# A fused attention and routed-expert kernel: per-tile transfers, another order of the row maxima, and attention's gate folded into the output weights

### What does this kernel compute?

```python
# B=8, S=512, D=256, 16 heads of 16, 8 experts, F=1024
mod = (silu(c) @ wmod).reshape(8, 6, 1, 256)
sa, ca, ga, sb, cb, gb = (mod[:, i] for i in range(6))
ga = (2*(ga >= 0) - 1) * maximum(abs(ga), 0.25)         # gb the same
h = layernorm(x) * (1 + ca) + sa
Q, K, V = h @ Wq.T + bq, h @ Wk.T + bk, h @ Wv.T + bv    # rotary on Q and K
w = softmax(where(causal, Q K^T / 4, -1e9))
x = x + ga * ((w @ V) @ Wo.T + bo)
h = layernorm(x) * (1 + cb) + sb
route = argmax(softmax(h @ switch_w + switch_b))         # one expert per token
x = x + gb * p_max * (gelu(h @ w1[e] + b1[e]) @ w2[e] + b2[e])
```

### Which lines change?

The gate `ga` was multiplied onto each output projection by VectorE. Now GpSimd multiplies it into a copy of Wo for each batch (two operations of 128x256 elements in the third and fourth unit of a batch), and VectorE adds the product straight from PSUM to the row. The shots of the maxima go by query tile 2, 2, 1, 3, 3, 0 in place of 3, 3, 2, 2, 1, 0, and TensorE waits for the tiles of queries and keys that a shot needs, not for all four; the copy of the last keys of a batch moves from the end of one unit to the first shot of the next, as in the other units. Transfers of x, of the result rows and of the gate rows go by tiles of 128 tokens. In the tail five normalisations move from VectorE to ScalarE, in two operations each, and one transpose moves behind the output projections.

```diff
-MAX_SHOTS = [(QT - 1 - blk, first, n) for blk, first, n in shots(lambda blk: P * (QT - blk))]
+MAX_SHOTS = [(qt, first, n) for want in (2, 1, 3, 0)
+             for qt, first, n in [(QT - 1 - blk, first, n) for blk, first, n in shots(lambda blk: P * (QT - blk))] if qt == want]
...
-                if s == 0 and g == 0:
-                    pe.wait_ge(qt_kept, V + QT)
-                    pe.wait_ge(kt_kept, V + QT)
+                if g == 0:
+                    pe.wait_ge(qt_kept, V + qt + 1)
+                    pe.wait_ge(kt_kept, V + qt + 1)
...
             for U in range(NU):
-                for m in (2 * U, 2 * U + 1):
-                    if m + 2 < 2 * NU:
-                        load_piece(m + 2)
-                    store_piece(m)
-                if U % 4 == 1 and U // 4 + 3 < B:
-                    load_xs(U // 4 + 3)
-                if U % 4 == 2:
-                    spread_gate(U // 4)
-                if U % 4 == 0 and U >= 8:
-                    b = U // 4 - 2
-                    store_rows(b)
-                    load_mods(b + 2)
-                    load_xr(b + 2)
+                if 2 * U + 2 < 2 * NU:
+                    load_piece(2 * U + 2)
+                store_piece(2 * U)
+                if U >= STORE_LAG:
+                    store_rows(U - STORE_LAG)
+                if U + 3 * QT + 1 < NT:
+                    load_xs(U + 3 * QT + 1)
+                if 2 * U + 3 < 2 * NU:
+                    load_piece(2 * U + 3)
+                store_piece(2 * U + 1)
+                spread_gate(U)
+                if 2 * QT <= U + 1 < NT:
+                    load_xr(U + 1)
...
+            def gate_weights(b, k):
+
+                if k == 0:
+                    pool.wait_ge(wt_kept, 4)
+                    pool.wait_ge(gate_loaded[b % 2], 16 * (b // 2 + 1))
+                    ge(pool, o_ps, QT * (b - 1))
+                nc.gpsimd.tensor_tensor(wo_gated[:, b % 2, k, :], w_o[:, k, :], mod_rows[:, b % 2, 0, :], ALU.mult).then_inc(wo_scaled, 1)
...
                 clear_future(U, 0)
+                if U % QT >= QT - KC:
+                    gate_weights(U // QT, U % QT - QT + KC)
                 if T < NT:
                     rotate(T)
...
             def project_out(X, ps):
+                par, t = place(X)
+                if t == 0:
+                    pe.wait_ge(wo_scaled, KC * (X // QT + 1))
                 pe.wait_ge(att_kept, X + 1)
                 o = ps[:, KC * P:KC * P + D]
                 for k in range(KC):
-                    last = mm(o, att_t[:, X % QT, k, :], w_o[:, k, :], start=(k == 0), stop=(k == KC - 1), skip_group_check=True)
+                    last = mm(o, att_t[:, X % QT, k, :], wo_gated[:, par, k, :], start=(k == 0), stop=(k == KC - 1), skip_group_check=True)
...
                     if s == 0 and U:
-                        if U - 1 + LEAD < NT and U % G != G - 1:
+                        if U - 1 + LEAD < NT:
                             keep_kt(U - 1 + LEAD, ps_a[:, :])
                         keep_u(U - 1)
...
-                if T < NT and V % G == G - 1:
-                    keep_kt(T, ps_a[:, :])
...
+            def row_hat(Y):
+                par, t = place(Y)
+                at, h = Y % 2, rows[:, par, t, 0:D]
+                act.wait_ge(shift_found, Y - first + 2)
+                ge(act, rows_stored[Y % 2], tile_stores(Y - 2 * QT))
+                nc.scalar.activation(h, rows[:, par, t, D:2 * D], ACT.Identity, bias=row_shift[:, at:at + 1]).then_inc(centred, 1)
+                act.wait_ge(centred, Y - first + 2)
+                act.wait_ge(row_rs, Y + 1)
+                nc.scalar.activation(h, h, ACT.Copy, scale=row_rstd[:, at:at + 1]).then_inc(hat_done, 1)
...
-                nc.vector.tensor_tensor(gated[:, :], ps[:, KC * P:KC * P + D], mod_rows[:, par, 0, :], ALU.mult).then_inc(gated_done, 1)
-                dve.wait_ge(gated_done, X + 1)
                 x1 = rows[:, par, t, D:2 * D]
-                nc.vector.tensor_tensor(x1, x1, gated[:, :], ALU.add).then_inc(x1_done, 1)
+                nc.vector.tensor_tensor(x1, ps[:, KC * P:KC * P + D], x1, ALU.add).then_inc(x1_done, 1)
```

More of the change, by code:

```diff
@@ L40 @@
 LAG = 7
+STORE_LAG = 6
 WARM = 56
@@ L68, in ge, with tile_loads, loaded_by, tile_stores @@
     eng.wait_ge(sem, count)
+def tile_loads(X):
+    return 16 if X < 2 * QT else 16 * ((X - 2 * QT) // 2 + 2)
+def loaded_by(X):
+    return X // QT if X < 2 * QT else X % 2
+def tile_stores(X):
+    return 16 * (X // 2 + 1)
 def build(nc, x, wq, bq, wk, bk, wv, bv, wo, bo, switch_w, switch_b, w1, b1, w2, b2, c, wmod,
@@ L121, in attention_part @@
         row_rstd = sb("row_rstd", [P, 2])
+        row_shift = sb("row_shift", [P, 2])
         h_tr = sb("h_tr", [P, QT, KC, P])
@@ L146, in attention_part @@
         halves = sb("halves", [P, 2, 2 * PIECE], F16)
-        gated = sb("gated", [P, D])
+        wo_gated = sb("wo_gated", [P, 2, KC, D])
         w_qkv = sb("w_qkv", [P, KC, 3 * D])
@@ L205, in attention_part @@
         xr_loaded = [sem("xr_loaded0"), sem("xr_loaded1")]
-        const_loaded, bv_spread, const_ps, const_added, const_kept = (sem("const_loaded"), sem("bv_spread"), sem("const_ps"),
+        gate_loaded = [sem("gate_loaded0"), sem("gate_loaded1")]
+        const_loaded, const_ps, const_added, const_kept = (sem("const_loaded"), sem("const_ps"),
                                                                      sem("const_added"), sem("const_kept"))
@@ L209, in attention_part @@
         rows_stored = [sem("rows_stored0"), sem("rows_stored1")]
-        sw_loaded, sw_b_loaded, sw_cleared = sem("sw_loaded"), sem("sw_b_loaded"), sem("sw_cleared")
+        sw_loaded, sw_cleared = sem("sw_loaded"), sem("sw_cleared")
         row_stats, row_mv_done, row_var, row_rs = sem("row_stats"), sem("row_mv_done"), sem("row_var"), sem("row_rs")
         hat_done, scaled_done, h_done = sem("hat_done"), sem("scaled_done"), sem("h_done")
+        shift_found, centred = sem("row_shift_found"), sem("row_centred")
         htr_ps, htr_kept = sem("htr_ps"), sem("htr_kept")
@@ L238, in attention_part @@
         recip_done, att_done = sem("recip_done"), sem("att_done")
-        o_ps, gated_done, x1_done = sem("o_ps"), sem("gated_done"), sem("x1_done")
+        o_ps, wo_scaled, x1_done = sem("o_ps"), sem("wo_scaled"), sem("x1_done")
         block = ctx.enter_context(nc.Block())
@@ L274, in _ @@
             sp.dma_start(sw[:, :, 0:E], switch_w.rearrange("(c p) e -> p c e", p=P)).then_inc(sw_loaded, 16)
-            sp.dma_start(sw_b[:, :], switch_b.partition_broadcast(P)).then_inc(sw_b_loaded, 16)
+            sp.dma_start(sw_b[:, :], switch_b.partition_broadcast(P)).then_inc(sw_loaded, 16)
             sp.wait_ge(bias_split, 3)
@@ L282, in _, with load_gate @@
                 sp.dma_start(rows[:, b, :, D:2 * D], x_v[b]).then_inc(xr_loaded[b], 16)
+            def load_gate(b):
+                sp.dma_start(mod_rows[:, b % 2, 0:4:3, :], mods_dram[1:5:3, b, :].partition_broadcast(P)).then_inc(gate_loaded[b % 2], 16)
             def load_mods(b):
[L286 to L307, removed]
+                sp.dma_start(mod_rows[:, b % 2, 1:3, :], mods_dram[2:4, b, :].partition_broadcast(P)).then_inc(mods_loaded[b % 2], 16)
@@ new lines, in load_xs, with store_rows @@
+            def load_xs(T):
+                par, t = place(T)
+                sp.wait_ge(xhat_done, T - 2 * QT + 1)
+                sp.wait_ge(xs_loaded[T % 2], tile_loads(T) - 16)
+                sp.dma_start(xs[:, par, t, :], x_v[T // QT][:, t, :]).then_inc(xs_loaded[T % 2], 16)
+            def store_rows(X):
+                par, t = place(X)
+                sp.wait_ge(x1_done, X + 1)
+                sp.wait_ge(h_done, X + 1)
+                ge(sp, rows_stored[X % 2], tile_stores(X - 2))
+                sp.dma_start(rows_v[X // QT][:, t, :], rows[:, par, t, :]).then_inc(rows_stored[X % 2], 16)
@@ new lines, in load_xr, with spread_gate @@
+            def load_xr(X):
+                par, t = place(X)
+                sp.wait_ge(rows_stored[X % 2], tile_stores(X - 2 * QT))
+                sp.wait_ge(xr_loaded[X % 2], tile_loads(X) - 16)
+                sp.dma_start(rows[:, par, t, D:2 * D], x_v[X // QT][:, t, :]).then_inc(xr_loaded[X % 2], 16)
+            def spread_gate(X):
+                sp.dma_start(row_dram[X * P:(X + 1) * P, AT_GATE:AT_GATE + D],
+                             mods_dram[0, X // QT, :].partition_broadcast(P)).then_inc(gate_rows_saved, 16)
@@ L323, in _ @@
                 load_piece(m)
-            load_xs(2)
+            for T in range(2 * QT, 3 * QT + 1):
+                load_xs(T)
             sp.wait_ge(mods_kept, 1)
@@ L329, in _ @@
             for b in range(2):
+                load_gate(b)
                 load_mods(b)
             for U in range(NU):
-                for m in (2 * U, 2 * U + 1):
-                    if m + 2 < 2 * NU:
-                        load_piece(m + 2)
-                    store_piece(m)
```

(86 more changed lines are left out.)

### Where does the old version spend its time?

How to read it: one execution, slowest core, us unless ns; L and a number is a source line. 1 busy time by engine, 2 the same in 40 slices (tenths; PEclk the granted TensorE clock), 3 DMA queues, 4 the chain that set the end, 5 groups by cost and what they waited for, 6 DMA issues and landing times. The chain is left out here.

```text
span 806.6 us, 20744 instructions
## 1 busy us (share of the span) xinstructions
PE 710.1 (88%) x7310; PEld 437.0 (54%) x7310; DVE 625.2 (78%) x1270; ACT 499.4 (62%) x991; POOL 441.3 (55%) x561
## 2 busy tenths in 40 slices
PE   6868889999999899899899786764999999999993
PEld 5533444555445455454454443343777777777772
DVE  4777878989999899899898774368577777777674
ACT  1326878878888788787888885432444444444441
POOL 4313555877877678677687676632233443434321
PEclk8998999999999999999999998876999999999997
DMA  8003242334526427325334545358356564423000
GB/s 263 30 1 105 82 108 77 105 106 128 171 70 155 156 83 182 108 89 175 83 101 158 111 138 139 66 187 340 102 178 186 163 192 138 143 74 92 25 20 0
DMA packets 59889, 97.46 MB, mean 121 GB/s; under 512 B 6932, under 2 KB 40845, under 8 KB 59280
## 3 DMA queue, kind: packets, MB, share of 16 engines
q1 hardware_dynamic: 54800, 79.35, 33.7%
q0 software_dynamic: 4992, 16.79, 6.7%
HBM read 69.47 MB, written 34.51 MB: 129 GB/s over the span
## 5 line engine op out<-in xcount | busy, mean ns | idle before, releaser
L1049 DVE TENSOR_REDUCE row_max<-ps_max 128x2 f32<-128x1024 f32 (+2 forms) x192 | 199.9, 1041 | 37.6 <-PE ps_max L604 37.3
L874 ACT ACTIVATE prob<-ps_sc 128x1024 f32<-128x1024 f32 (+1 forms) x192 | 169.3, 882 | 60.1 <-PE ps_sc L631 55.5
L1410 PE MATMUL ps_h<-tok_t,w_all 128*128 128x128 f16 x1872 | 156.8, 220 | 2.5 <-issue 2.1
L1410 PEld LDWEIGHTS ps_h<-tok_t,w_all 128*128 x1872 | 132.1, 98 | 44.2 <-issue 4.2
L394 POOL TENSOR_SCALAR_AFFINE_SELECT prob<-prob 128x512 f32<-128x512 f32 x128 | 85.6, 669 | 96.5 <-ACT prob L874 92.2
L1323 POOL DMA_INDIRECT slot_mem<-row_dram,token x39 | 47.3, 1212 | 137.2 <-DVE y L1620 117.7
L1424 PE MATMUL ps_y<-w_all,hid_parts 128*128 x312 | 118.5, 381 | 2.9 <-DVE hid_parts L1595 2.3
L1480 ACT ACTIVATE hid<-ps_h,b_t 128x128 f32<-128x128 f32 x312 | 89.3, 373 | 51.1 <-PE ps_h L1410 51.1
L644 PE MATMUL ps_pv<-prob,v_sb 128*32 128x512 f32 (+3 forms) x1024 | 90.4, 448 | 0.9 <-POOL prob L394 0.9
L597 PE MATMUL ps_max<-k_t,q_t 64*128 64x256 f16 (+3 forms) x512 | 68.6, 306 | 21.5 <-DVE row_max L1049 9.1
L1426 PE MATMUL ps_y<-w_all,hid_parts 128*128 x312 | 85.1, 273 | 0.0
(11 more groups left out here) (255 smaller groups left out, 1353.3 us busy)
## 6 DMA issues: line engine op xcount, KB each, us to landing
raw<-w SPq DMA_DIRECT2D x64, 256.0 KB, 3.1
w_dram<-halves SPq DMA_DIRECT2D x64, 256.0 KB, 3.4
w_all<-w_dram SPq DMA_DIRECT2D x20, 512.0 KB
row_dram<-rows SPq DMA_DIRECT2D x8, 1024.0 KB, 5.0
w_all<-w_dram SPq DMA_DIRECT2D x3, 2048.0 KB, 13.4
xs<-x SPq DMA_DIRECT2D x8, 512.0 KB, 5.1
rows<-x SPq DMA_DIRECT2D x8, 512.0 KB, 9.4
mod_rows<-mods_dram SPq DMA_DIRECT2D x8, 512.0 KB, 12.6
```

Of the source, the lines that this page charges most:

```text
L874: nc.scalar.activation(p_kb[:, :, first * L:(first + n) * L], ps_sc[:, :, 0:n * L], ACT.Exp, scale=SCALE).then_inc(exp_done, 1)
L1049: nc.vector.tensor_reduce(dst, ps_max[:, :, 0:n * L].rearrange("p j (m l) -> p j m l", m=n), AX.X, ALU.max).then_inc(max_done, 1)
L1410: last = mm(o, w[:, :, k, f, :][:, bass.ds(e, 1), :].rearrange("p e m -> p (e m)"), tok_t[:, j % 2, piece, k, :], start=(n == 0 and f % HF ...
```

### What were the times without the change?

| stretch of the profiled execution, us | PE busy | DVE busy | ACT busy | POOL busy | PE clock granted | DMA share |
|---|---|---|---|---|---|---|
| 0 to 35 | 26.27 | 21.19 | 8.37 | 15.72 | 0.85 | 0.53 |
| 75 to 430 (units) | 334.00 | 319.15 | 296.38 | 254.83 | 1.00 | 0.42 |
| 470 to 500 (last units) | 22.09 | 18.48 | 20.82 | 18.88 | 0.90 | 0.57 |
| 500 to 540 (tail) | 25.94 | 17.92 | 16.15 | 25.34 | 0.80 | 0.39 |
| 540 to 806 (routed part) | 239.36 | 187.92 | 108.33 | 89.35 | 0.96 | 0.41 |

### What was expected?

VectorE and TensorE were taken to bound each attention unit of about 14.3 us in turns. New order +11, border waits -9, transfers -2, last units and tail -6 sum to -6 us: 802 us, range 790 to 814.

### Did it help?

Change in run time: -1.3%.

The changed kernel takes 797.68 us (median of 4 runs, 797.59 to 798.25) against 808.6 us (807.25 to 810.7) for the kernel before on the same chip: a ratio of 0.9865, 95% interval 0.9843 to 0.9887.

The account below looks back on a forecast made before the run.

Parts of the forecast that it names:

- Smoother transfers take perhaps 2 us from ScalarE's waits: In ScalarE's waits for the weight stores: smoother transfers would save perhaps 2 us.
- The saved VectorE time becomes a longer wait: In TensorE's half of an attention unit: the 0.8 us a unit saved by the merged residual nearly all becomes longer waiting.
- The 16 products on GpSimd: Where GpSimd idles for the rotary products: 16 products of about 0.77 us, counted as nothing.
- The new order costs 0.4 us in 27 units and gives 1.25 us back at seven borders: VectorE's half lengthens, about +11 us over 27 units; TensorE's wait for a batch's last key tile goes, -9 us.
- shorter score products in TensorE's half: In TensorE's half of a unit: shorter score products take 0.1 to 0.15 us off the new order's 0.56 us cost.
- The last units and the tail give some 6 us: Units without projections and the tail (four residuals, four normalisations on ScalarE, last store 256 KB, not 1 MB): some 6 us.
- The sum for the other side: Strongest contrary case: 0.56 us paid in 31 units (+17 us), border wait returns, tail bound elsewhere: about 817 us; slower 0.25.

### Why the time fell by 11 us where 6 were forecast

The direction and the range (790 to 814 us) held. The mechanisms named were the right ones, but two terms were badly mis-sized, with opposite signs: the transfers were worth 8 to 9 us more than forecast and the new order cost about 4 us more. That they partly cancelled was luck; with the old order of the maxima, the changed kernel took 793.08 us.

- **The main cause.** The whole net gain is the transfers. With batch transfers put back into the changed kernel it took 809.0 us (ratio to before 1.0002), and tile transfers alone in the kernel before gave 798.35 us (0.9881) against 797.68 us with everything. The other three parts cancel: with one part put back at a time the changed kernel took 793.08 us without the new order, 800.16 us without the merged gate and 799.54 us with the old tail, so one part cost 4.6 us and two gave 2.5 and 1.9 us. (Of the last two figures 1.2 and 2.2 us stand, in the profiled executions, in one unit that ran at a lower clock, so the parts themselves may be worth less.) The old queue had, one after another, a 1,024 KB store of rows, the modulation rows, a load of x that waited for that store, and then a weight store that ScalarE needed. Issuing just that load of x a unit later, with all sizes kept, gave 798.53 us. Tile transfers change sizes and places in the queue together; that they work in the same way is read from the traces, in which the waits for weight stores go in both kernels.
- **"Smoother transfers take perhaps 2 us from ScalarE's waits": the term that was mis-sized most.** Tile transfers alone were worth 4.4 us in the 27 units with projections (385.75 to 381.33 us), 5.1 us in the last unit before the tail (16.48 to 11.42 us) and 1.3 us in the tail. In that last unit ScalarE had waited 3.98 us, and TensorE's clock then fell to 0.50 for 5 us, which the forecast did not have. ScalarE's 9.6 us of such waits were on the page before, and the forecast took 2 us of them; nearly all were on the path, since in the old order a unit has no slack for them. The Trainium skill, in "DMA: Bandwidth & Descriptors", section "Queues, rings and completion order", says that each DMA engine consumes descriptors in ring order. The trace agrees as far as it shows: with 512 KB of x in front of it the weight store was waited for until 9.7 us after its issue began, without them until 8.1 us.
- **"The saved VectorE time becomes a longer wait": right.** With the old order of maxima and tile transfers, merging the residual and moving the products to GpSimd took 17.2 us of work off VectorE in the 27 units (26.3 to 9.1 us for the 22 residuals there, 0.8 us each as forecast). VectorE's waits for the maxima grew from 13.5 to 28.2 us between 100 and 400 us, and the 27 units took 381.14 us against 381.33 us: 0.2 us gained. The 16 products on GpSimd cost nothing visible, as forecast.
- **"The new order costs 0.4 us in 27 units and gives 1.25 us back at seven borders", +2 us net: the mechanism was right, the net too small.** It cost 6.0 us net (387.18 against 381.14 us for the 27 units, with the old order put back into the changed kernel). A plain unit grew by 0.54 us, not 0.4. Two reductions of 1.22 us behind the rotary product where two of 0.95 us had been account for 0.54 to 0.56 us; the forecast took off 0.1 to 0.15 us for shorter score products in TensorE's half, and that half shrank by only 0.06 us. Two VectorE operations whose lengths changed (the last section) add 0.1 us net. At the borders the wait that went was 1.0 us (14.68 against 13.67 us with the old order), so that a border unit gained 0.47 us net, not 0.85, and six of the seven borders lie in the 27 units (the seventh, just behind them, gained 0.47 us as well, 14.35 to 13.88 us). The second units of a batch lost only 0.1 to 0.2 us.
- **"The last units and the tail give some 6 us".** The last four units gave 5.9 us, of which the transfers account for 5.1, and the tail gave 4.3 us (38.74 to 34.47 us). Put back one at a time in the changed kernel, batch transfers lengthened the tail by 2.4 us, the gate on VectorE by 1.4 us, the five normalisations (the forecast says four) on VectorE with the old place of one transpose by 1.0 us.
- **The sum for the other side.** The forecast's "about 817 us" does not follow from its own conditions: 807.45 us, 17 us more for the order, 2 us less for the transfers, and nothing back from the border or the tail make 822 us. It is 817 us only if the tail's 6 us are taken off too.
- **What stays open.** The 1.6 us less before the first negated maxima (59.63 to 58.04 us) are not explained. In the kernel that moved only a later load they were reached at 58.55 us, so two thirds of it varied without any change there. How the 3 us of the long wait divide between the later issue and the 512 KB in front was read from two traces, not tried apart.

### What carries over to other kernels?

In this kernel a queue that waited for one transfer held back every transfer behind it. Look for the load that waits for a store, ask what is issued after it, and move it behind the transfers that somebody needs soon; here moving one load was worth as much as the whole change. When two engines bound a loop in turns, an operation has the price of its half only: find the wait that stands behind it before counting its time. And a wait can cost more than its own length: here TensorE had little to do during a wait of 4 us, its clock was halved for the next 5 us, and the unit lost 5 us.

### What did the runs show of the hardware?

- The first unit without projections ran at different granted clocks in kernels that do nearly the same work there: in the changed kernel with the old order of the maxima 1.00 in 14.35 us, but with tile transfers alone 0.50 in a part of it, in 17.62 us; with the old tail put back 0.79 in 16.06 us, against 1.00 in 13.88 us with the change. Before the fall in the second of these TensorE was busy 2.23 of 3.7 us. In the first it was busy 2.33 of 3.8 us at the same place (439.2 to 443 us) and the clock stayed at 1.00, so this figure alone does not tell the two apart. So 2 to 3 us of a profiled execution of these kernels can come from the clock alone, as much as each of two parts tried here (the gate and the tail) was worth. The Trainium skill, in "TensorE: Matmul & The Clock Gate", section "What's actually happening", says that the gate is at half or full rate only; the trace agrees, whole windows stand at 0.50 or 1.00 and those in which it changes between the two.
- One VectorE operation took twice as long after its neighbours moved: the subtraction for the low parts of the keys (`k_aug`) had a median of 420 ns before and 852 ns after, and the normalisation (`xhat`) next to it went from 724 to 402 ns. Nothing in either was changed. In both kernels the long one is the one that began while GpSimd ran a mask. After the change the mask runs from 257.58 to 258.23 us, the subtraction begins at 257.66 (0.85 us) and the normalisation at 258.43 us (0.40 us). Before, masks ran from 256.19 to 257.80 us, the subtraction began at 256.11 (0.42 us) and the normalisation at 256.44 us (0.72 us). It holds without exception in the two traces: of the 128 such operations (32 of each in each kernel) the 46 that began while a mask ran took 0.72 to 0.85 us and the 82 others 0.40 to 0.52 us. That GpSimd is the cause was not tried by an edit.
